# Two small attentions on one core: ScalarE, not VectorE, copies the turned row maxima into the queries' stack

## The chip, the cores and the metric

The program runs on one core of a Trainium2 chip. Its time is the device time of one execution in microseconds (us); the time shown for a kernel is the median of several executions. Five engines work at once, each through its own list in order: PE (TensorE), DVE (VectorE), ACT (ScalarE), POOL (GpSimd) and SP (SyncE, which only issues DMAs here). They wait for each other through semaphores.

## The reference, cut to what matters

Four layers follow each other on an input of 4 batches x 512 tokens x 128 channels. Each adds its result to x:

```python
x = x + _L0_attn_ref(_layernorm(x), ...)   # 1st attention: 16 heads of size 64, low-rank keys and values
x = x + _L0_ffn_ref(_layernorm(x), ...)    # a block with an attention of its own (the 2nd) and 8 experts, top 2
x = x + _L1_attn_ref(_layernorm(x), ...)   # 3rd attention
x = x + _L1_ffn_ref(_layernorm(x), ...)    # gated feed-forward
```

The 2nd and the 3rd attention have 16 heads of size 8. Per batch and head both compute

```python
scores = einsum('bqhd,bkhd->bhqk', q, k) / sqrt(8)
probs  = softmax(where(causal, scores, -inf))
out    = einsum('bhqk,bkhd->bqhd', probs, v)
```

The 2nd turns its queries and keys by a rotary embedding first; the 3rd does not.

## The kernel before, in words

**Stages.** The program has a first attention (A0, A1 in a loop, A2), the second (B0, then B1 three times written out, then B2), routing and experts (M0, M1), the third attention (C0, C1 three times, C2) and the last feed-forward (F0, F1). B1, B2, C1 and C2 hold one batch each: eight batches in all that the change touches. B0 and C0 are the work ahead of their first batch. B2 has the routing of the experts beside it, C2 the first layer norms of the feed-forward. The three C1 have, beside a batch, the normalisation and the q and k products of the next batch; the three B1 have the same and the rotation.

**A batch of a small attention.** It runs over 40 tiles of scores of 128x512 (keys down, queries across), 10 tiles to a group of 4 heads, so 4 groups. Step n of the loop takes tile n. In each step PE computes the scores of tile n into one of two banks (L1005), then a tile of *maxima*, the same products with the queries down, into one of four banks called `work` (L980, and L982 for the causal part). This tile is 15 steps ahead of the scores. ACT takes the exponential of tile n (L1561) into `PS`, POOL sets what is not causal in it to zero (L855), and PE multiplies tiles by the values (L1045), in three calls to a group: for its first four tiles at the group's step 7 from the start (counting 1), for the next four behind the first scores of the next group, for the last two behind its third. DVE reduces each tile of maxima to its row maxima in `MX` (L1822, L1826).

**The turned maxima.** The softmax's shift rides in the product itself: `QS`, the queries' stack, has 72 rows of query pieces and, in rows 96 to 107, the negated row maxima of its four heads in three bf16 pieces; `KS` has ones in the matching rows. In the sixth step of a group DVE splits the maxima of the *next* group into pieces (`split_maxima`, L1839 to L1842). In the eighth step (`n % GROUP_TILES == GROUP_TILES - 3`, with `GROUP_TILES` = 10) PE turns them into a `work` bank (`turn_max`, L991), and DVE copies the 12 rows to all four heads of the next group (`turned`, L1850): 12 partitions, 4 x 512 elements, bf16, source in PSUM. Before the first scores of a group PE waits until that copy has been made:

```python
if g > 0 and n % GROUP_TILES == 0:
    s.work.wait_copied(pe, b, f"turn{g}")
```

A batch has such a copy for groups 1, 2 and 3 (`turn1` to `turn3`) and, but for the last, one for group 0 of the next batch (`next_turn`), which PE waits for at the batch's very end. With `turn0` of B0 (made by DVE during A2) and of C0 there are 32 copies: 2, 24 between two groups of a batch, and 6 between batches.

**What sets the order.** Every engine's list is written out by the step loops: `attention` on DVE, `small_attention_of` on ACT and on PE. Nothing is planned by costs. Within a step, ACT first does the exponential (`small_exponential`), then at some steps takes finished values out (L1570, `small_take_out`), then what is done beside (`more`). At a batch's end it does that for group 3 and copies the next batch's values product into `VS` (L1542), which PE makes (L1266) behind its last L1045.

**In C1**, POOL splits the q and k of the next batch into pieces (L874, L876, L878) behind DVE's first piece (L2016), between the masks of two tiles. SP then writes the pieces to DRAM and reads them back as `QS` and `KS`, and the next batch's maxima wait for these reads.

## Time and profile before

| | |
|---|---|
| median of 3 runs | 1137.45 us (1137.05 to 1143.2) |
| profiled execution | 1132.56 us, its span 1130.8 us |
| PE busy | 956.8 us (85%) |
| DVE busy | 861.3 us (76%) |
| ACT busy | 585.9 us (52%) |
| POOL busy | 565.7 us (50%) |
| granted TensorE clock, mean | 0.922 |

The execution's own time lies 1.8 us above the span, which runs from its first to its last instruction. The stages of the change lie at 515 to 742 us (B1 and B2) and at 895 to 1090 us (C1 and C2). In a row, "x16" counts instructions, and what stands in brackets at a row's end is how long the engine had stood idle before it, and what released it.

### The profile page before, as it was taken

Reading aid. Unit: us, or ns where it says so; the run is one execution under the profiler, and the core shown is the slowest. Engines: PE = TensorE matmul, PEld = TensorE weight load, DVE = VectorE, ACT = ScalarE, POOL = GpSimd, SP = SyncE. Lnnn points to the kernel's source line nnn. Section 1 sums busy time; section 2 is a strip of 40 time slices with the busy share of each in tenths; the row PEclk is TensorE's granted clock in tenths of the full one; section 3 lists DMA queues with packets and bytes.
Section 4 is the critical chain, followed back from the end, with each engine's and each line's share of the span. In section 5 each row is a group of like instructions: output and inputs, shape, how many; then the busy total and the mean of one; then the engine's idle time right before and its main releaser. Section 6 shows DMA issues by size and latency. Waiting matters only on the chain.

```text
span 1130.8 us, 20110 instructions
## 1 busy us (share of the span) xinstructions
PE 956.8 (85%) x6316; PEld 641.7 (57%) x6348; DVE 861.3 (76%) x2224; ACT 585.9 (52%) x1042; POOL 565.7 (50%) x958
## 2 busy tenths in 40 slices
PE   6899999999999989987888888762993778888888
PEld 3477777777677767765444545332881434444535
DVE  4879977998799968997798989843114799897953
ACT  3467745774677545762445445442540345555551
POOL 2188727873787467872434343214706644453330
PEclk9999999999999989998998988855995899999999
DMA  5000000000000000623303032003312531313101
GB/s 152 1 2 1 1 1 1 0 0 0 1 0 0 0 20 14 123 64 112 101 23 100 22 101 69 1 10 30 73 43 57 122 91 33 101 36 95 35 1 38
DMA packets 60048, 47.41 MB, mean 42 GB/s; under 512 B 14292, under 2 KB 56376, under 8 KB 59960
## 3 DMA queue, kind: packets, MB, share of 16 engines
q1 hardware_dynamic: 57272, 41.81, 13.9%
q0 software_dynamic: 2688, 4.54, 2.6%
q8 instruction: 41, 0.67, 0.2%
q14 instruction: 47, 0.39, 0.1%
HBM read 33.11 MB, written 12.58 MB: 40 GB/s over the span
## 4 chain that ended last, share of the span: by engine, by line
PE 54%; DVE 27%; issue 7%; POOL 4%; ACT 3%; DMA 3%; SPq 2%; another core or an unknown queue 0%; DVEq 0%; ACTq 0%; POOLq 0%
PE work L971 9%; PE scores L1009 8%; PE values L1031 8%; PE work L980 6%; DVE MX L1826 6%; PE values L1045 5%; PE work L1158 3%; PE scores L1005 3%; PE values L1381 3%; PE scores L1010 2%; DVE QS L1850 2%; DVE sums L1873 2%; DVE MX L1822 2%; DVE stats L1776 1%; DMA KS<-k_pieces 1%
## 5 line engine op out<-in xcount | busy, mean ns | idle before, releaser
L1561 ACT ACTIVATE PS<-scores 128x512 f32<-128x512 f32 x320 | 186.4, 599 | 184.0 <-PE scores L1005 181.9
L855 POOL TENSOR_SCALAR_AFFINE_SELECT PS<-PS 128x256 f32<-128x256 f32 (+1 forms) x320 | 117.5, 375 | 223.5 <-ACT PS L1561 221.7
L847 POOL TENSOR_TENSOR PL<-full,PH 128x512 fp32r<-128x512 f32 x160 | 205.8, 1286 | 29.3 <-POOL full L835 29.1
L1826 DVE TENSOR_REDUCE MX<-work 128x1 f32<-128x512 f32 (+2 forms) x384 | 176.9, 502 | 35.9 <-PE work L982 35.3
L980 PE MATMUL work<-KS,QS 72*128 72x512 bf16 (+3 forms) x512 | 140.9, 315 | 18.1 <-DMA KS<-k_pieces 8.9
L1536 ACT ACTIVATE full<-scores 128x512 f32<-128x512 f32 x160 | 95.4, 597 | 113.1 <-PE scores L1010 79.2
L1005 PE MATMUL scores<-QS,KS 108*128 108x384 bf16 (+3 forms) x512 | 130.0, 317 | 21.9 <-DVE QS L1850 11.3
L1818 DVE CUSTOM_DVE_ANT_0 work<-work,causal 128x128 f32<-128x128 f32 (+3 forms) x256 | 119.8, 500 | 27.0 <-PE work L980 25.2
L835 POOL TENSOR_SCALAR_AFFINE_SELECT PH<-PH 128x256 fp32r<-128x256 f32 (+1 forms) x160 | 60.1, 376 | 139.2 <-ACT PH L1537 138.9
L1873 DVE RECIPROCAL sums<-sums 128x128 f32<-128x128 f32 x128 | 120.5, 942 | 0.0
L1045 PE MATMUL values<-PS,VS 128*32 128x512 f32 (+3 forms) x1024 | 97.3, 483 | 8.6 <-POOL PS L855 8.5
L982 PE MATMUL work<-causal,identb 128*128 128x128 bf16 x512 | 100.1, 227 | 0.0
L1009 PE MATMUL scores<-QH,latH 128*128 128x128 f32 (+3 forms) x256 | 95.8, 374 | 2.5 <-DVE latL L1965 2.5
L1031 PE MATMUL values<-PH,VH 128*128 128x128 f32 (+3 forms) x256 | 93.5, 426 | 2.4 <-POOL PH L835 1.7
L1537 ACT ACTIVATE PH<-scores 128x512 fp32r<-128x512 f32 x160 | 94.8, 593 | 0.0
L1005 PEld LDWEIGHTS scores<-QS,KS 108*128 108x128 bf16 x512 | 42.3, 101 | 83.1 <-ACT PS L1561 42.2
L1009 PE MATMUL scores<-QL,latH 128*128 128x128 f32 (+3 forms) x256 | 83.5, 326 | 0.0
L1009 PE MATMUL scores<-QH,latL 128*128 128x128 f32 (+3 forms) x256 | 83.3, 325 | 0.0
L980 PEld LDWEIGHTS work<-KS,QS 72*128 72x128 bf16 x512 | 51.8, 101 | 48.7 <-DMA KS<-k_pieces 11.0
L1869 DVE TENSOR_TENSOR yT<-yT,sums 128x128 f32<-128x128 f32 x128 | 72.0, 563 | 1.3
L1031 PE MATMUL values<-PL,VH 128*128 128x128 f32 (+3 forms) x256 | 67.7, 325 | 3.5 <-POOL PL L847 3.5
L1010 PE MATMUL scores<-MT,selb 128*128 128x384 bf16 (+3 forms) x224 | 68.0, 303 | 0.0
(221 smaller groups left out, 2082.3 us busy)
## 6 DMA issues: line engine op xcount, KB each, us to landing
QS<-q_pieces SPq DMA_DIRECT2D x93, 96.0 KB
KS<-k_pieces SPq DMA_DIRECT2D x93, 96.0 KB
k_pieces<-piece SPq DMA_DIRECT2D x40, 128.0 KB, 2.4
q_pieces<-piece SPq DMA_DIRECT2D x24, 128.0 KB, 2.4
W<-in_w SPq DMA_DIRECT2D x1, 2048.0 KB, 8.1
exp_out<-sums SPq DMA_DIRECT2D x8, 256.0 KB, 2.3
rows_home<-yT SPq DMA_DIRECT2D x4, 256.0 KB, 2.3
out<-X SPq DMA_DIRECT2D x4, 256.0 KB, 2.3
```

What stands on the lines that cost most here:

```text
L847: nc.gpsimd.tensor_tensor(PL[:, n % P_RING, :], full[:, n % FULL_RING, :], PH[:, n % P_RING, :].bitcast(F32), ALU.subtract).then_inc(s.low ...
L855: nc.gpsimd.affine_select(blocks, blocks, [[0, blocks.shape[1]], [1, P]], ALU.is_ge, nought, base=0, channel_multiplier=-1).then_inc(s.cau ...
L971: pe.matmul(work[s.work.bank(name)][:, :], lhsT, rhs, start=True, stop=True).then_inc(s.work.ready.sem, 1)
L980: last = pe.matmul(bank[:, c:c + w], q(h, i * P, (i + 1) * P), k(h, 0, w), start=True, stop=added)
L1005: last = pe.matmul(bank[:, c:c + w], passes[0][1](h, q0, q0 + P), passes[0][0](h, q0, q0 + w), start=True, stop=True)
L1009: pe.matmul(bank[:, c:c + w], key(h, q0, q0 + P), q(h, q0, q0 + w), start=k == 0, stop=False)
L1031: last = pe.matmul(pv[use % PV_BANKS][0:block.shape[1], T - w:T], block, part[:, n % P_RING, c:c + w], start=first, stop=final, skip_group ...
L1045: last = pe.matmul(pv[g % PV_BANKS][row:row + COLS, T - w:T], VS[:, j, h, :], PS[:, slot, c:c + w], start=j == 0, stop=j == 2, skip_group_ ...
L1561: nc.scalar.activation(PS[:, n % PS_RING, :], st[n % ST_BANKS][:, :], ACT.Exp, scale=HD_S ** -0.5).then_inc(s.probs.sem, 1)
L1818: last = v.tensor_tensor_reduce(src[:, c:c + w], src[:, c:c + w], causal[:, T - w:T], 1.0, -3e38, ALU.add, ALU.max, MX[:, g % 2, i, h % GR ...
L1826: last = v.tensor_reduce(MX[:, g % 2, i, h % GROUP:h % GROUP + 1], src[:, c:c + w], AX_X, ALU.max, negate=True)
L1873: v.reciprocal(sums[:, p % 2, tokens], sums[:, p % 2, tokens]).then_inc(s.inverse.sem, 1)
```

## The change

ACT makes all 32 copies, by a new function `turned_rows`, and DVE none. ACT's copy stands behind the exponential of the group's ninth tile (`n % GROUP_TILES == GROUP_TILES - 2`), one step later than DVE's copy stood in DVE's own list, and ahead of the exponential of the tenth. What waits for the copy, and what PE, POOL and SP do, is the same. The first attention (`s.high is not None`) keeps its copy on DVE.

```diff
+            def turned_rows(s, name, g):
+
+                s.work.wait_ready(act, 0, name)
+                rows = bank(s, name)[:, :].bitcast(BF16)[SHIFT_ROW:SHIFTED, 0:T].rearrange("p (o t) -> p o t", o=1)
+                nc.scalar.activation(QS[SHIFT_ROW:SHIFTED, GROUP * g:GROUP * g + GROUP, :],
+                                     rows.to_broadcast([SHIFTED - SHIFT_ROW, GROUP, T]), ACT.Copy).then_inc(free(s, name), 1)
+
+            def small_attention_of(s, b, more, is_last=False):
                 for n in range(STEPS + 1):
                     if n < ST_TILES:
                         small_exponential(s, b, n)
+                    g = n // GROUP_TILES + 1
+                    if n < ST_TILES and n % GROUP_TILES == GROUP_TILES - 2:
+                        if g < GROUPS:
+                            turned_rows(s, f"turn{g}", g)
+                        elif not is_last:
+                            turned_rows(s, "next_turn", 0)
                     for g in range(GROUPS):
                         if pv_step(group_calls(g) - 1) + 1 == n:
                             small_take_out(s, b, g)
...
+                if n == ST_TILES - 2:
+                    turned_rows(B0, "turn0", 0)
...
+            turned_rows(C0, "turn0", 0)
             small_values(C0, 0)
...
             def turned(s, b, name, g):
                 s.work.wait_ready(dve, b, name)
                 src = bank(s, name)[:, :].bitcast(BF16)
-                if s.high is None:
-
-                    rows = src[SHIFT_ROW:SHIFTED, 0:T].rearrange("p (o t) -> p o t", o=1)
-                    last = v.tensor_copy(QS[SHIFT_ROW:SHIFTED, GROUP * g:GROUP * g + GROUP, :],
-                                         rows.to_broadcast([SHIFTED - SHIFT_ROW, GROUP, T]))
-                else:
-                    last = v.tensor_copy(MT[:, g % 2, :], src[:, 0:T])
-                last.then_inc(free(s, name), 1)
+                v.tensor_copy(MT[:, g % 2, :], src[:, 0:T]).then_inc(free(s, name), 1)
...
-                        if g < GROUPS and n % GROUP_TILES == GROUP_TILES - 3:
+                        if s.high is not None and g < GROUPS and n % GROUP_TILES == GROUP_TILES - 3:
                             turned(s, b, f"turn{g}", g)
...
-                        if following is not None and n == ST_TILES - 3:
+                        if s.high is not None and following is not None and n == ST_TILES - 3:
                             turned(s, b, "next_turn", 0)
```

ACT's list in the first batch of the second attention, from its start to the values of group 0, before (L1643 is the next batch's turned tokens, L1570 the values of a group):

```order
L1561 ACTIVATE PS<-scores 128x512 x7
L1643 ACTIVATE hT<-work,ln 128x512
L1561 ACTIVATE PS<-scores 128x512 x7
L1570 ACTIVATE yT<-values 128x512
L1561 ACTIVATE PS<-scores 128x512 x10
L1570 ACTIVATE yT<-values 128x512
```

and now (L1576 is the copy):

```order
L1561 ACTIVATE PS<-scores 128x512 x7
L1656 ACTIVATE hT<-work,ln 128x512
L1561 ACTIVATE PS<-scores 128x512 x2
L1576 ACTIVATE QS<-work 12x2048
L1561 ACTIVATE PS<-scores 128x512 x5
L1570 ACTIVATE yT<-values 128x512
L1561 ACTIVATE PS<-scores 128x512 x5
L1576 ACTIVATE QS<-work 12x2048
```

The copy has come between the ninth and the tenth exponential of each group.

ACT's list at the end of that batch, before (L1542 is the values product of the next batch):

```order
L1561 ACTIVATE PS<-scores 128x512 x6
L1570 ACTIVATE yT<-values 128x512
L1542 ACTIVATE VS<-work 128x64x8
L1561 ACTIVATE PS<-scores 128x512 x4
L1542 ACTIVATE yT<-work 128x512
```

and now:

```order
L1561 ACTIVATE PS<-scores 128x512 x5
L1576 ACTIVATE QS<-work 12x2048
L1561 ACTIVATE PS<-scores 128x512
L1570 ACTIVATE yT<-values 128x512
L1542 ACTIVATE VS<-work 128x64x8
L1561 ACTIVATE PS<-scores 128x512 x4
```

Here the copy stands ahead of the batch's fortieth and last exponential.

DVE's list around the second boundary between groups in the same batch, before:

```order
L1842 TENSOR_TENSOR MS<-MR,MS 128x4x4
L1826 TENSOR_REDUCE MX<-work 128x1 x2
L1892 RECIPROCAL inv<-work 128x16
L1896 TENSOR_TENSOR yT<-work,inv 128x4x32
L1826 TENSOR_REDUCE MX<-work 128x1
L1850 COPY QS<-work 12x2048
L1822 TENSOR_REDUCE MX<-work 128x2
```

and now (the same instructions have other line numbers):

```order
L1858 TENSOR_TENSOR MS<-MR,MS 128x4x4
L1842 TENSOR_REDUCE MX<-work 128x1 x2
L1902 RECIPROCAL inv<-work 128x16
L1906 TENSOR_TENSOR yT<-work,inv 128x4x32
L1842 TENSOR_REDUCE MX<-work 128x1
L1838 TENSOR_REDUCE MX<-work 128x2
```

The copy has left DVE's list, and nothing else in it has moved.

## Rows read from the trace of the kernel before

**Rows 1.** The page: busy time, and the chain that ended last, by engine.

```profile
PE 956.8 (85%) x6316; PEld 641.7 (57%) x6348; DVE 861.3 (76%) x2224; ACT 585.9 (52%) x1042; POOL 565.7 (50%) x958
PE 54%; DVE 27%; issue 7%; POOL 4%; ACT 3%; DMA 3%; SPq 2%; another core or an unknown queue 0%; DVEq 0%; ACTq 0%; POOLq 0%
```

**Rows 2.** Waits, whole program: engine line <- releaser: total us, times, longest us.

```profile
PEld scores L1005 <- DVE QS L1850: 14.3, 16, 1.0
PE scores L1005 <- DVE QS L1850: 11.3, 16, 0.8
```

**Rows 3.** Groups by line and form: busy us, mean ns | idle before.

```profile
L1850 DVE COPY QS<-work 12x2048 bf16<-12x2048 bf16 x32 | 39.4, 1230 | 1.5 <-PE work L991 0.6
L1561 ACT ACTIVATE PS<-scores 128x512 f32<-128x512 f32 x320 | 186.4, 599 | 184.0 <-PE scores L1005 181.9
L1542 ACT ACTIVATE QS<-work 72x512 bf16<-72x512 f32 x4 | 2.4, 592 | 7.9 <-PE work L1469 7.8
L1542 ACT ACTIVATE M<-work 128x128 f32<-128x128 f32 x8 | 1.8, 280 | 0.8 <-PE work L1166 0.6
```

**Rows 4.** Timeline, first batch of B1, second boundary: start us, us, what.

```profile
544.98 0.60 ACT L1561 ACTIVATE PS<-scores 128x512 f32<-128x512 f32 x1 [1.62 <-PE scores L1005]
546.25 0.60 ACT L1561 ACTIVATE PS<-scores 128x512 f32<-128x512 f32 x1 [0.67 <-PE scores L1005]
...
546.05 1.23 DVE L1850 COPY QS<-work 12x2048 bf16<-12x2048 bf16 x1
...
544.32 0.40 PE L991 MATMUL work<-identb,MS 128*128 128x128 bf16 x4 [1.32 <-DVE MS L1842]
...
547.34 0.39 PE L1005 MATMUL scores<-QS,KS 108*128 108x512 bf16 x1 [0.79 <-DVE QS L1850]
```

**Rows 5.** Timeline, C2, first boundary between groups.

```profile
1057.90 1.16 ACT L1561 ACTIVATE PS<-scores 128x512 f32<-128x512 f32 x2 [0.68 <-PE scores L1005]
...
1057.87 1.23 DVE L1850 COPY QS<-work 12x2048 bf16<-12x2048 bf16 x1
...
1059.16 0.39 PE L1005 MATMUL scores<-QS,KS 108*128 108x512 bf16 x1 [0.39 <-DVE QS L1850]
```

**Rows 6.** Timeline, end of the second batch of B1: ACT, POOL, PE.

```profile
623.14 1.32 ACT L1561 ACTIVATE PS<-scores 128x512 f32<-128x512 f32 x2 [1.06 <-PE scores L1005]
624.77 0.60 ACT L1561 ACTIVATE PS<-scores 128x512 f32<-128x512 f32 x1 [0.31 <-PE scores L1005]
...
625.44 0.41 POOL L855 TENSOR_SCALAR_AFFINE_SELECT PS<-PS 128x256 f32<-128x256 f32 x1 [0.50 <-ACT PS L1561]
...
625.01 1.53 PE L1045 MATMUL values<-PS,VS 128*32 128x384 f32 x24
626.47 1.16 PE L1266 MATMUL work<-small,hT 128*128 128x128 f32 x8
```

**Rows 7.** Timeline, second batch of C1, behind the first boundary: POOL, PE.

```profile
957.77 1.16 POOL L874 TENSOR_TENSOR sums<-H,piece 128x512 f32<-128x512 f32 x1 [2.00 <-DVE piece L2016]
...
960.79 0.84 POOL L855 TENSOR_SCALAR_AFFINE_SELECT PS<-PS 128x256 f32<-128x256 f32 x2
...
958.98 1.07 PE L971 MATMUL work<-hT,small 128*128 128x512 f32 x2
961.26 0.62 PE L1045 MATMUL values<-PS,VS 128*32 128x256 f32 x5 [1.20 <-POOL PS L855]
```

**Rows 8.** Four stretches: length, busy us (instructions) of PE, PEld, DVE, ACT, POOL; PEclk.

```profile
697.40:706.30 8.90, 8.70 (x69) 4.64 (x67) 8.70 (x27) 5.86 (x11) 3.30 (x7) 0.81 0.11 31
725.60:735.00 9.40, 3.36 (x32) 0.99 (x30) 9.16 (x16) 4.06 (x8) 2.98 (x5) 0.84 0.00 0
970.80:976.50 5.70, 5.64 (x42) 2.20 (x43) 3.30 (x7) 2.11 (x4) 0.91 (x4) 0.70 0.74 178
983.50:987.70 4.20, 4.13 (x43) 1.97 (x44) 3.35 (x9) 2.13 (x4) 0.93 (x4) 1.00 0.50 135
```

**Rows 9.** The chain that ended last, third batch of C1: start us, us, what.

```profile
1024.99 3.25 DMA KS<-k_pieces
```

More of the change, by code:

```diff
@@ L1570, in small_take_out @@
                 nc.scalar.activation(yS[:, g % 2, :], pv[g % PV_BANKS][:, :], ACT.Copy).then_inc(s.y.sem, 1)
-            def small_attention_of(s, b, more):
+            def turned_rows(s, name, g):
[4 more added lines that the diff above has]
+            def small_attention_of(s, b, more, is_last=False):
                 for n in range(STEPS + 1):
@@ L1663, in more_last @@
                     beside(n)
-                small_attention_of(last, 0, more_last)
+                small_attention_of(last, 0, more_last, True)
                 copy(last, 0, "yT", yN)
@@ L1877, in first_maximum @@
                 if name == "turn0":
-                    turned(s, 0, name, 0)
+                    if s.high is not None:
+                        turned(s, 0, name, 0)
                 else:
@@ L2084, in before_second @@
                     split_maxima(B0, 0, b_step, 0, "max")
-                if n == ST_TILES - 3:
-                    turned(B0, 0, "turn0", 0)
             attention(A2, 0, step, 1, before_second, None)
```

## The prediction, made before the kernel ran

> **What bounds the kernel now.** I read the page first: busy time and the chain that ended last, by engine [rows 1]. PE is busy 85% of the span and holds 54% of the chain; DVE is busy 76% and holds 27%; ACT is busy 52% and holds 3%. The reader is to see that DVE's time matters in places, and that ACT has room on average but is not asked for it on average. Then the waits: PE's first scores of a group stood waiting for DVE's copy 16 times, 11.3 us in all on PE, 14.3 us at its weight loads [rows 2]. In the timeline of such a boundary [rows 4], DVE splits the maxima, PE turns them (to 544.72), DVE reduces, divides, reduces, and copies from 546.05 to 547.28, and PE starts the next group at 547.34 after 0.79 us of nothing. At these places the copy is on the path. So the question is not who has room, but when ACT's copy would end.
>
> **The size of the new copy.** DVE's copy takes 1.230 us each time, 39.4 us in all [rows 3]. No row shows ACT on 2048 elements. Its 512-element forms take 0.592 to 0.599 us, its 128-element form 0.280 us, and the number of partitions (128 or 72) or a bf16 target changes nothing [rows 3]. So 384 elements more cost about 0.32 us, and 2048 cost 0.597 + 1536 x 0.32/384 = 1.88 us. Bounds: 1.23 us, if it reads bf16 as fast as DVE does, and 4 x 0.597 = 2.39 us, if each head pays a start of its own. I take 1.88, since it follows two sizes of the same operation. The Trainium skill (ScalarE: Activation LUTs, "What ACT_TABLE_LOAD costs") gives an ACTIVATE with immediate operands 186 ns + 0.833 ns an element, in bf16 as in fp32; by that the copy is 1.89 us, an estimate from the page. The same page ("Rules for kernel authors") says to use VectorE, not ScalarE, for operations this simple; the row of DVE's copy, 0.65 us shorter, agrees, and that rule speaks against this change.
>
> Consecutive exponentials overlap by 0.04 us (two take 1.16 [rows 5]), so ACT's copy ends 1.88 - 0.04 = 1.84 us behind the end of the ninth exponential. PE's turning is always done by then (544.72 against 545.58 [rows 4]).
>
> **The boundaries between groups (24).** Before, DVE's copy ended some time behind the end of the ninth exponential. I call that the gap. It is 547.28 - 545.58 = 1.70 us in the first batch of B1 [rows 4]: ACT's copy would end 0.14 later than DVE's. In C2 the ninth exponential ends at about 1058.50 and the copy at 1059.10, a gap of 0.60 [rows 5]: ACT is 1.24 later. I read the gap for all 24. In 17, PE started its scores 0.05 us behind the copy's end, so there the difference is PE's own delay, 1.84 less the gap.
> - Of these, six in B1 (0.14 three times, 0.93 twice, 0.71), two and two in the first two batches of C1 (0.13 or 0.14 each), one in the last C1 (0.93) and the first two of C2 (1.24, 0.49) have nothing on another engine beside them: together **+6.2 us**. Rows 4 are the first of them, rows 5 the last but one.
> - At the first boundary of the three B1 batches PE came 0.6 to 0.9 us after the copy, for other work. There 1.84 less the gap less that slack leaves 0.40, 0.31 and 0.31: **+1.0 us**.
> - DVE's work after a boundary gets nothing from the 1.23 us in these cases: it then waits for PE's next maxima anyway.
>
> **Where DVE itself is the path.** In B2 DVE is busy 8.70 of 8.90 us behind the first boundary and 9.16 of 9.40 behind the third [rows 8], with the routing. PE's delay hides under it, and DVE is 1.23 earlier each time; the second boundary gives +0.24: **-2.2 us**. Behind the first boundary in C1, the last two tiles of the group are masked only after POOL's pieces of q, which wait for DVE; PE stands 1.20 us for POOL [rows 7]. DVE's pieces come 0.6 to 1.0 us earlier now, but PE arrives 0.8 to 0.9 later: the first two batches gain 0.7 and 0.3. In the third the chain runs through POOL, SP and the stack's DMA, which lands at 1028.24 [rows 9]: it gains 0.6, and the delay of that batch's second boundary, 0.87, hides in it. C2's third is alike, 0.3. Together **-1.9 us**.
>
> **Between batches (6).** Here PE does not wait for the copy. But ACT's copy stands ahead of the fortieth exponential. The ninth of the group ends at 624.46 [rows 6]; the fortieth runs 624.77 to 625.37, POOL masks it to 625.85, and PE's last eight products with the values start at 625.90, without a stop. Now: copy 624.42 to 626.30, exponential 626.26 to 626.86, mask 626.93 to 627.34, and PE starts at 627.39, 1.49 later. PE has only the values product and the next batch behind it, in order. Nothing hides it: 6 x 1.5 = **+9.0 us**. Half that if PE's clock and order leave slack elsewhere; it is the term I would look at first.
>
> The same delay of the tenth exponential within a batch costs nothing: behind the next group's first scores PE has maxima and 16 products with the values before it needs that bank. The two `turn0` copies lie in A2 and C0: DVE saves up to 1.23 us at the end of A2, ACT's last exponentials there come up to 1.84 later; I take 0. ACT's Copy needs no table of its own: copies lie among the exponentials now.
>
> **The sum**: 6.2 + 1.0 - 2.2 - 1.9 + 9.0 = 12.1 us. On the profiled execution, 1132.56 us, that is 1144.7. The median of the runs shown is 1137.45, 4.9 above that execution, and the change does not touch the difference: **1149.5 us**. With the copy at 1.23 us every boundary is 0.65 us earlier: the 17 come out near -1, the batch ends at 6 x 0.85 = +5, B2, C1 and C2 with A2 near -8, in all about -4. With 2.39 us, each of about 22 places is 0.51 later: +23.
>
> **Rivals.**
> - *The clock falls too.* PE stands up to 2 us at a boundary now, not 0.8. The granted clock over 5.7 us behind one boundary was 0.70, between its levels of 1.2 and 2.4 GHz, after such a stop; the like stretch elsewhere, at 1.00, took 4.2 us [rows 8]: 1.5 us each. For: B has such stretches already. Against: of the boundaries in C, most kept 1.00 through the same stop. At 4 to 8 more boundaries: +6 to +12, so 1155 to 1162.
> - *The copy is quicker on ACT.* At the DVE's own rate the sum is -4 and the time 1133 to 1139: no change. For: bf16 in and out, 12 partitions. Against: ACT's rows show no dependence on either.
> - *Faster.* DVE holds 27% of the chain, and 17 of its copies lie on it, 17 x 1.23 = 21 us. If the copy ended on ACT by the time PE has done its maxima, PE's 11.3 us of waits [rows 2] would go, and the second half of DVE's pay in B2: 1122 to 1130. It needs ACT's copy to end about 0.8 us ahead of DVE's, so to take some 0.3 us at the mean gap of 1.07; it decides below about 1 us.
> - *That the copy isn't where it says*: ACT's list has it behind the ninth exponential of every group, so I give this nothing.
>
> **Chances.** The forecast as worked out 0.58 (its own range 1143 to 1156); the clock 0.14; the quick copy 0.20; faster 0.08. 0.5% of this time, 5.7 us, is about what a measurement of this kernel can tell from no change. Slower by more: the clock and nearly all of the forecast, 0.70. Within: 0.22. Faster: 0.08. The range leaves out the faster case and the far end of the clock: 1137 to 1162.
>
> **What would show it.** Each step has its row in the changed profile: the copy's mean (1.88 us; it fails below 1.5); PE's wait at L1005 for the copy, now ACT's, on 17 to 24 of 24 boundaries and about 1 to 2 us each; a wait of PE's L1045 for POOL at the six batch ends, some 1.5 us; PE's busy time unchanged but for the clock, which should stay near 0.92. I am wrong if the copy ends before PE needs it, or if PE's delay at the batch ends is made up by DVE, which waits there less than it seems.

## The result

The changed kernel takes 1154.4 us (median of 4 runs, 1150.3 to 1157.2), the kernel before 1137.3 beside it: a ratio of 1.0137, with 95% interval 1.0105 to 1.0169. Timed again, below, it was 1.0158 (1.0124 to 1.0192). So it is slower by 15.6 to 18.0 us, where 12.1 were forecast. (A ratio is taken from all fast executions of both kernels and is not the quotient of the two medians.) The profiled execution took 1154.3 us (span 1152.6, granted clock 0.917) against 1132.6 (1130.8, 0.922) before: 21.8 us more, in part because the execution profiled before was one of its kernel's fastest.

The page of the changed kernel, busy time and the chain that ended last, to be held against [rows 1]:

```profile
PE 967.1 (84%) x6316; PEld 644.5 (56%) x6348; DVE 827.1 (72%) x2192; ACT 644.3 (56%) x1074; POOL 565.2 (49%) x958
PE 58%; DVE 17%; issue 8%; ACT 7%; POOL 4%; DMA 3%; SPq 2%; another core or an unknown queue 1%; ACTq 0%; POOLq 0%; DVEq 0%
```

DVE gave up 34 us of busy time, ACT took on 58, and the time went up. PE's busy time rose by 10 with the same instructions. ACT's share of the chain rose from 3% to 7%. The new copy in the groups by line (busy us, mean ns of one | idle before), against the DVE copy of [rows 3]:

```profile
L1576 ACT ACTIVATE QS<-work 12x2048 bf16<-12x2048 bf16 x32 | 59.8, 1869 | 9.9 <-PE work L991 9.2
```

And the waits (engine line <- releaser: total us, times, longest us), against [rows 2]:

```profile
DVE MX L1842 <- PE work L982: 88.3, 69, 4.5
PE scores L1005 <- ACT QS L1576: 25.5, 21, 2.0
```

PE stands 25.5 us for the copy where it stood 11.3, and DVE stands 88.3 us for PE's maxima. In the trace of before that last wait was 35.3 us:

```profile
DVE MX L1826 <- PE work L982: 35.3, 33, 2.4
```

Most of what DVE was given are longer waits; where it is the path, it did gain (B2's last group, below).

**A boundary.** The timeline of the second batch of B1 at its second boundary (start us, us, what, and in brackets the wait before it), as [rows 4] for the first batch:

```profile
603.18 0.60 ACT L1561 ACTIVATE PS<-scores 128x512 f32<-128x512 f32 x1 [1.62 <-PE scores L1005]
603.80 1.87 ACT L1576 ACTIVATE QS<-work 12x2048 bf16<-12x2048 bf16 x1
605.69 1.27 ACT L1561 ACTIVATE PS<-scores 128x512 f32<-128x512 f32 x2
...
605.72 0.61 PE L1005 MATMUL scores<-QS,KS 108*128 108x512 bf16 x1 [0.58 <-ACT QS L1576]
```

The copy starts 0.02 us behind the ninth exponential's end (603.78), ends at 605.67, and PE's first scores start at 605.72, 1.94 us behind that exponential.

**The end of a batch.** The same batch where it ends, as [rows 6]:

```profile
629.61 0.60 ACT L1561 ACTIVATE PS<-scores 128x512 f32<-128x512 f32 x1
630.23 1.87 ACT L1576 ACTIVATE QS<-work 12x2048 bf16<-12x2048 bf16 x1
632.12 0.60 ACT L1561 ACTIVATE PS<-scores 128x512 f32<-128x512 f32 x1
...
632.78 0.41 POOL L855 TENSOR_SCALAR_AFFINE_SELECT PS<-PS 128x256 f32<-128x256 f32 x1 [2.11 <-ACT PS L1561]
...
630.75 1.07 PE L1045 MATMUL values<-PS,VS 128*32 128x384 f32 x16
633.24 0.64 PE L1045 MATMUL values<-PS,VS 128*32 128x256 f32 x8 [1.42 <-POOL PS L855]
```

The 24 products that ran in one piece before are now 16 and 8, with 1.42 us of nothing between them, while the fortieth exponential stands behind the copy.

**Group by group.** The time from one group's first scores (the load of their weights) to the next one's is the measure that tells most. Where a group has the full clock throughout it mostly repeats to 0.02 us from execution to execution (the largest difference is 0.20, 12.96 and 13.16 us in the kernel before). An equal mean clock below 1 is not enough: it matters where in the group the low clock lies. One first group of B1 took 17.77 us in one execution of the changed kernel and 16.67 in another, both at 0.90. Windows of the second batch of C1, its four groups (length, busy us (instructions) of PE, PEld, DVE, ACT, POOL; PEclk; share of the DMA engines, GB/s). Before:

```profile
943.43:956.27 12.84, 10.33 (x85) 6.63 (x84) 11.67 (x36) 6.78 (x13) 4.53 (x10) 1.00 0.08 22
956.27:970.85 14.58, 10.50 (x94) 5.20 (x91) 13.16 (x30) 6.67 (x12) 9.83 (x17) 1.00 0.27 73
970.85:983.56 12.71, 10.97 (x88) 5.16 (x88) 10.09 (x26) 6.24 (x11) 3.64 (x10) 0.87 0.41 97
983.56:995.25 11.69, 11.51 (x120) 6.37 (x121) 10.51 (x24) 6.80 (x12) 3.61 (x10) 1.00 0.28 77
...
726.85:744.28 17.43, 8.65 (x51) 2.46 (x51) 14.64 (x30) 12.09 (x25) 4.36 (x9) 0.65 0.00 0
...
515.80:744.30 228.50, 186.73 (x1474) 99.15 (x1473) 196.35 (x523) 113.10 (x201) 83.94 (x185) 0.88 0.20 55
894.20:1086.60 192.40, 160.41 (x1421) 85.75 (x1419) 163.95 (x419) 105.06 (x187) 79.65 (x181) 0.98 0.22 59
```

After:

```profile
959.67:973.50 13.83, 10.56 (x85) 6.68 (x83) 11.98 (x38) 8.59 (x14) 4.54 (x10) 1.00 0.01 1
973.50:987.38 13.88, 10.39 (x90) 5.17 (x90) 12.31 (x28) 7.96 (x13) 9.19 (x16) 1.00 0.28 76
987.38:998.71 11.33, 9.49 (x88) 4.88 (x88) 8.96 (x24) 7.97 (x13) 3.64 (x10) 1.00 0.47 113
998.71:1012.00 13.29, 11.68 (x119) 6.36 (x120) 8.04 (x20) 9.13 (x14) 4.01 (x11) 1.00 0.29 85
...
742.70:757.54 14.84, 9.71 (x51) 2.62 (x52) 12.23 (x23) 12.40 (x25) 4.18 (x9) 0.55 0.00 0
...
513.60:757.50 243.90, 191.72 (x1473) 99.45 (x1471) 179.94 (x508) 140.52 (x216) 83.95 (x184) 0.87 0.20 54
905.40:1107.20 201.80, 165.75 (x1420) 88.28 (x1419) 148.36 (x403) 132.26 (x202) 79.63 (x181) 0.95 0.22 58
```

The fourth group holds a batch's end: 11.69 became 13.29, +1.60, with PE just as busy. The first boundary's delay shows in the first group, +0.99, and 0.70 of it comes back in the second. The fifth row of each is B2's last group, where DVE is the path: 17.43 became about 14.8. The last two rows of each are the two small attentions whole (B1 with B2, C1 with C2): +15.4 and +9.4, 24.8 us; the rest of the program gave 3.0 back. Of these, 2.2 lie ahead of the first scores, which start at 515.78 and 513.61 us; in two executions of the kernel before they start at 515.78 and 518.18, so this much is also the difference between executions.

### The profile page after: what moved, and what is told of

Read it like the earlier page. It is cut to its first block, busy times and chain, and to the rows that moved or that the text cites. A ratio compares the mean times of both kernels' runs of the same rounds, so it can differ in the third digit from the quotient of the medians.

```text
span 1152.6 us, 20110 instructions
## 1 busy us (share of the span) xinstructions
PE 967.1 (84%) x6316; PEld 644.5 (56%) x6348; DVE 827.1 (72%) x2192; ACT 644.3 (56%) x1074; POOL 565.2 (49%) x958
## 4 chain that ended last, share of the span: by engine, by line
PE 58%; DVE 17%; issue 8%; ACT 7%; POOL 4%; DMA 3%; SPq 2%; another core or an unknown queue 1%; ACTq 0%; POOLq 0%; DVEq 0%
PE work L971 10%; PE scores L1009 8%; PE values L1031 8%; PE work L980 6%; PE values L1045 6%; PE scores L1005 4%; ACT QS L1576 4%; PE work L1158 3%; PE values L1381 2%; DVE MX L1842 2%; PE scores L1010 2%; DMA KS<-k_pieces 1%; DVE sums L1882 1%; PE work L982 1%; DMA k_pieces<-piece 1%
## 5 line engine op out<-in xcount | busy, mean ns | idle before, releaser
L1842 DVE TENSOR_REDUCE MX<-work 128x1 f32<-128x512 f32 (+2 forms) x384 | 179.7, 504 | 89.3 <-PE work L982 88.3
L1005 PE MATMUL scores<-QS,KS 108*128 108x384 bf16 (+3 forms) x512 | 133.0, 323 | 32.3 <-ACT QS L1576 25.5
L980 PE MATMUL work<-KS,QS 72*128 72x512 bf16 (+3 forms) x512 | 144.2, 321 | 15.1 <-DMA KS<-k_pieces 6.6
L1045 PE MATMUL values<-PS,VS 128*32 128x512 f32 (+3 forms) x1024 | 101.4, 497 | 12.8 <-POOL PS L855 12.7
L980 PEld LDWEIGHTS work<-KS,QS 72*128 72x128 bf16 x512 | 52.5, 103 | 46.2 <-DVE yT L1906 9.0
```

What stands on the lines that cost most here:

```text
L980: last = pe.matmul(bank[:, c:c + w], q(h, i * P, (i + 1) * P), k(h, 0, w), start=True, stop=added)
L1005: last = pe.matmul(bank[:, c:c + w], passes[0][1](h, q0, q0 + P), passes[0][0](h, q0, q0 + w), start=True, stop=True)
L1045: last = pe.matmul(pv[g % PV_BANKS][row:row + COLS, T - w:T], VS[:, j, h, :], PS[:, slot, c:c + w], start=j == 0, stop=j == 2, skip_group_ ...
L1842: last = v.tensor_reduce(MX[:, g % 2, i, h % GROUP:h % GROUP + 1], src[:, c:c + w], AX_X, ALU.max, negate=True)
```

## The experiments

Each is compared with the kernel before on the same chip; "own cost" below is the sum over groups of equal or nearly equal granted clock.

**The batch ends back on DVE.** The changed kernel, with the copies at the six batch ends as before:

```diff
-                        if g < GROUPS:
-                            turned_rows(s, f"turn{g}", g)
-                        elif not is_last:
-                            turned_rows(s, "next_turn", 0)
+                    if g < GROUPS and n % GROUP_TILES == GROUP_TILES - 2:
+                        turned_rows(s, f"turn{g}", g)
...
-                        if s.high is not None and following is not None and n == ST_TILES - 3:
+                        if following is not None and n == ST_TILES - 3:
                             turned(s, b, "next_turn", 0)
```

> The change, but the six copies at the ends of the batches (next_turn) are DVE's again; ACT keeps the 24 between groups and the two turn0. Theory of the three terms (the copy's end sets PE's start between groups; the fortieth exponential sets PE's last products at a batch's end; DVE gives back a few us where it is the path): in the changed kernel a batch end took 4.50 us from the end of the ninth exponential to the next batch's first scores, before 2.89, so six ends are worth 1.61 x 6 = 9.7 us. This kernel should lie 9.7 us under the changed one, at +4 to +8 us against before (ratio 1.004 to 1.007), with the six ends at 2.9 us again and the 24 boundaries unchanged at 1.94 us or more. Rival, the clock: PE's longer stands at the 24 boundaries cost the granted clock, and the batch ends only shift it; then most of the loss stays, +12 us or more (ratio over 1.010), and the time at half clock in the small attentions stays over that of before by some 10 us.

Measured: 1.0110 (1.0086 to 1.0135), +12.5 us: above the 1.004 to 1.007 expected, and where the rival of the clock had it. Fourth groups are back at 11.69 us (one, at a clock of 0.87, took 13.25); the other groups are those of the changed kernel where the clock is the same. The rival's second sign, 10 us more at 1.2 GHz, came too (76 us in the two small attentions, against 65), but a second execution of the kernel before has 87, as shown below, so it proves nothing.

**Only the batch ends on ACT.** The kernel before, with `next_turn` alone moved:

```diff
+                    if n == ST_TILES - 2 and not is_last:
+                        turned_rows(s, "next_turn", 0)
```

> The complement: only the six copies at the batch ends are ACT's, behind the ninth exponential; the 24 between groups and the two turn0 stay with DVE. Three terms: +9.7 us against before (ratio about 1.0085), each end at 4.50 us instead of 2.89, PE's L1045 waiting for POOL there. If the two kernels' losses add up to that of the changed one (about +15.6 us), the terms are independent. Rival, that PE's delay at an end is made up inside the next batch, where DVE is often the path (the first group of B1 and of C1 starts with norms on DVE): the ends show 4.50 in the trace, but the time is within 3 us of before.

Measured: 1.0107 (1.0082 to 1.0132), +12.2 us (9.3 to 15.0). Five of the six ends take 13.29 us instead of 11.69 (the sixth 14.90, at a clock of 0.89), and no other group differs by more than 0.1 us at full clock. So this half of the change costs 6 x 1.60 = 9.6 us, inside the interval. The batch ends are a cost by themselves and nothing on DVE pays them back. The two halves measure 24.7 together, the whole 15.6 to 18.0, so they don't simply add. The own costs come to 17.3 - 9.6 = 7.7 for the first and 9.6 for the second (the sum is worked out in the next section): the second lies within its interval, the first below its own, 9.8 to 15.4. What the record says of that rest is in the next section.

**DVE copies a piece earlier.** The kernel before, with DVE's copy ahead of the row maxima of the same step:

```diff
+                        g = n // GROUP_TILES + 1
+                        early = s.high is None and g < GROUPS and n % GROUP_TILES == GROUP_TILES - 3
+                        if early:
+                            turned(s, b, f"turn{g}", g)
                         if not is_next:
...
-                        if g < GROUPS and n % GROUP_TILES == GROUP_TILES - 3:
+                        if not early and g < GROUPS and n % GROUP_TILES == GROUP_TILES - 3:
```

> The kernel before, with one instruction moved: in a group's eighth step DVE makes the copy ahead of that step's row maxima, not behind them (24 copies; the six at the ends stay). If the end of the copy is what PE's first scores wait for, the copy ends about 0.6 us earlier (one reduction of 0.60 to 0.69 us), PE has the scores and maxima of step ten done at about 0.8 us before the old end, so the 17 boundaries gain up to 0.6 us each outside B2: -8 us, ratio about 0.993. Rival: the row maxima that now come later free their bank later, PE stands for that bank instead, and the time is that of before (ratio 1.000) with a wait of PE's L980 for DVE's reduction in place of the wait for the copy. DVE's total stays the same, so a theory by which DVE's load matters, and not the moment of the copy, also says 1.000.

Measured: 1.0054 (1.0029 to 1.0078), +6.1 us, above both what was expected (0.993) and its rival (1.000). The timeline of that kernel at the third boundary of B1's second batch:

```profile
619.48 1.23 DVE L1850 COPY QS<-work 12x2048 bf16<-12x2048 bf16 x1 [0.50 <-PE work L991]
620.74 0.69 DVE L1826 TENSOR_REDUCE MX<-work 128x1 f32<-128x512 f32 x1
...
620.76 0.39 PE L1005 MATMUL scores<-QS,KS 108*128 108x512 bf16 x1 [0.20 <-DVE QS L1850]
621.49 0.39 PE L980 MATMUL work<-KS,QS 72*128 72x512 bf16 x1 [0.33 <-DVE MX L1826]
```

PE now stands 0.20 us for its scores, where the kernel before had 0.70 at this boundary (at second boundaries it is 0.19 instead of 0.79), but the reduction that the copy overtook frees a bank 0.7 us later, and PE's maxima stand 0.33 for it. The second groups of B1 fell from 14.29 to 13.70 us, and the ends of batches rose from 11.69 to 12.19, as the overtaken reduction now falls into the last group. Such gains and losses come to about nothing. What makes the kernel slower are the third groups of B1: 44.6 us together, against 39.2 and 40.4 in two executions of the kernel before. They are taken up below, behind the filling products.

**ACT copies behind the eighth exponential.** The changed kernel, one step earlier:

```diff
-                    if n < ST_TILES and n % GROUP_TILES == GROUP_TILES - 2:
+                    if n < ST_TILES and n % GROUP_TILES == GROUP_TILES - 3:
```

> The change, with ACT's copies in groups and at batch ends one exponential earlier, behind the eighth and ahead of the ninth (turn0 unchanged). PE's turning ends 0.26 to 0.9 us ahead of the ninth exponential's end. So the copy then starts when PE has turned, ends 1.87 us later, and the ninth exponential, whose bank PE's first scores of the next group need, ends 0.6 behind it: the first scores start about 2.5 us behind the end of the turning, against 2.8 in the changed kernel: 0.3 us less at some 22 places and the same at the ends, -5 to -7 us against the changed kernel, +9 to +12 against before (ratio 1.008 to 1.010). PE's wait at L1005 is then for the exponential, not for the copy. Rival: the order doesn't matter, only that ACT has 2.4 us to do between turning and first scores, and the ratio stays at 1.0137.

Measured: 1.0124 (1.0091 to 1.0156), +14.1 us, not to be told from the changed kernel; 1.008 to 1.010 was expected. At the second boundary of B1's second batch the copy, again 1869 ns, starts at 606.79, as soon as PE has turned the maxima, and ends 1.91 us behind the turning instead of 2.75. But the ninth exponential now stands behind it, and PE's first scores need the bank that this one reads:

```profile
609.42 0.59 PE L1005 MATMUL scores<-QS,KS 108*128 108x512 bf16 x1 [0.84 <-ACT PS L1561]
```

From turning to scores it is 2.67 us instead of 2.80 at six boundaries, and between 2.78 and 3.07 at fifteen of the others. At two first boundaries of B1, where the copy frees the bank of a product (next section), it is 2.92 instead of 3.76. Batch ends take 13.07 instead of 13.29, but the one third group of C1 at full clock 11.79 instead of 11.33. Moving the whole copy by one place on ACT's list changes little.

**Both kernels again, one more execution each.**

> The kernel before once more, for a second trace. If the granted clock is a matter of chance from one execution to the next, the time at half clock in the two small attentions (65 us of 418 in the first trace) differs from run to run by 10 us or more, and where a group of ten tiles has the same time at half clock as in the first trace, its length is the same within 0.1 us. If the clock's pattern is fixed by the kernel, both traces show half clock at the same groups. The first trace (1132.56 us) lies under all but one of the kernel's timed runs (median 1138.4), so by the first theory this one should show some 5 to 10 us more at half clock.

> The changed kernel once more, for a second trace: where neither trace has half clock in a group, I expect the group's length within 0.1 us of the first trace's, so that the change's own cost can be added up group by group apart from the clock. From the first traces of before and after that sum is about 18 us (three B1 batches at 3.9, C1 1.6, 2.0 and 1.2, C2 1.6, B2 about 0), against a time 21.8 us longer between these two traces; the rest, some 4 us, should be clock, and this run should come out near 1152 us.

Measured: 1142.5 and 1165.4 us, the second far above the 1152 expected. The windows of the two small attentions, of the kernel before again:

```profile
518.20:751.80 233.60, 190.28 (x1473) 100.19 (x1471) 196.82 (x523) 113.21 (x201) 83.59 (x184) 0.86 0.19 52
900.80:1096.60 195.80, 165.19 (x1420) 87.66 (x1420) 164.23 (x419) 105.34 (x187) 80.07 (x181) 0.95 0.22 59
...
927.10:939.82 12.72, 10.97 (x88) 5.21 (x88) 10.10 (x26) 6.24 (x11) 3.64 (x10) 0.87 0.35 98
```

The last row is the third group of C1's first batch, which in the first execution was:

```profile
920.51:931.74 11.23, 9.45 (x88) 4.87 (x88) 10.18 (x26) 6.21 (x11) 3.64 (x10) 1.00 0.42 109
```

The two small attentions of the changed kernel again:

```profile
515.40:758.90 243.50, 193.04 (x1474) 100.02 (x1473) 179.86 (x508) 140.79 (x216) 85.84 (x185) 0.86 0.20 54
907.30:1119.50 212.20, 175.37 (x1422) 91.68 (x1421) 148.96 (x403) 132.99 (x202) 79.69 (x182) 0.90 0.20 54
```

The same kernel before, in another execution, is 8.5 us longer in these two stretches, at a clock of 0.86 and 0.95 where it had 0.88 and 0.98. In the third group of C1's first batch, 12.72 us at 0.87 against 11.23 at 1.00, the instructions are the same; the clock is not.
**Products in PE's stands.** Three 512-wide products into the bank that PE's next scores overwrite, ahead of its wait at the first scores of a batch's third and fourth group (16 places), in the kernel before; four in the changed one:

```diff
+                if s.high is None and g > 1 and n % GROUP_TILES == 0:
+                    pe.wait_ge(s.probs.sem, s.probs.at(b, max(n - ST_BANKS + 1, 0)))
+                    for _ in range(3):
+                        pe.matmul(st[n % ST_BANKS][:, 0:512], identb[:, :], causal[:, :],
+                                  start=True, stop=True)
```

> The kernel before, with three products more on PE (128x512 bf16, constants, into the bank of scores that is written next anyway, 0.65 us) where it stands for the copy ahead of the first scores of groups 2 and 3, as soon as that bank is free; 16 places. The results are unchanged. Theory that stands of PE of 0.8 us at these places are what brings the half clock in the group behind them: less time at half clock in the two small attentions (under 60 us), and a ratio of 0.992 to 0.998. Rival, that the stands at these places have no part in the clock: the time at half clock stays at 65 to 80 us, and the ratio is 1.000 to 1.003 (where the stand is shorter than 0.65 us, in C2 and B2, the products cost 0.2 to 0.4 us each).

> The changed kernel, with four such products (0.87 us) at the same 16 places, where PE now stands 1.0 to 1.7 us for ACT's copy. Theory that the longer stands bring more half clock, and that this is part of the change's cost: the time at half clock in the small attentions falls from 84 us to below 75, and the ratio against before from 1.0137 to 1.008 to 1.011. Rival, that the cost is the waits alone: the stands are as long as before, only filled, and the ratio stays at 1.0137 or a little over it.

Measured: 1.0057 (1.0029 to 1.0085) and 1.0154 (1.0115 to 1.0192); 0.992 to 0.998 and 1.008 to 1.011 were expected. Groups of full clock keep their length (14.30, 11.69, 12.54 in the first; 14.48, 13.29, 10.16 in the second), so there the products hide in the stands. At the low clock they don't everywhere: at B2's second boundary it is 4.10 us from turning to scores in the first kernel, instead of 2.81. In the second kernel the clock did rise, as expected: its two small attentions have 66 us at 1.2 GHz, where three executions of the changed kernel have 83 to 111, and its six executions have a mean granted clock of 0.926, against values between 0.916 and 0.921 in the two series of the changed kernel. The time did not fall with it.

**Where it went: the third groups of B1.** In their sixth step PE begins the maxima of the *next* batch (L980), whose stack `KS` comes by DMA. PE's waits for it over the whole program, in the kernel before with filling products:

```profile
PE work L980 <- DMA KS<-k_pieces: 14.6, 8, 3.2
```

Before they were 8.9 and 6.5 us (two executions), with DVE's earlier copy 11.9, in the changed kernel 6.6, 6.6 and 6.9, and with filling products in it 14.7. The third group of B1's third batch, cut where these maxima start, before:

```profile
657.34:665.21 7.87, 7.75 (x48) 2.95 (x48) 4.23 (x9) 2.99 (x6) 1.17 (x4) 0.59 0.57 164
665.21:670.53 5.32, 4.53 (x40) 2.59 (x41) 5.12 (x14) 3.26 (x6) 2.44 (x6) 1.00 0.37 81
```

and with the filling products:

```profile
661.82:669.82 8.00, 4.84 (x48) 2.32 (x49) 4.64 (x10) 3.82 (x7) 2.00 (x6) 0.91 0.57 164
669.82:677.43 7.61, 7.50 (x42) 3.81 (x43) 4.45 (x12) 2.35 (x4) 1.56 (x4) 0.64 0.20 54
...
669.82 0.61 PE L980 MATMUL work<-KS,QS 72*128 72x512 bf16 x1 [3.16 <-DMA KS<-k_pieces]
```

The maxima start 7.9 to 8.0 us into the group either way, since the DMA lands then. Before, PE spent these 7.9 us mostly at the low clock and stood 0.40 us; at nearly full clock it did the same work, stood 3.16 us, and the low clock came behind the stand, where PE is the path: 7.61 us for the rest instead of 5.32. So it is not the mean of the clock that counts but where the low stretch falls. The three groups sum to 39.2 and 40.4 us before, 44.6 with DVE's earlier copy, 44.1 with filling products, 41.7 to 43.0 in the changed kernel and 48.2 with filling products in it. The two variants of the kernel before have 3.7 to 5.4 us more in these groups than it has, most of their 6.1 and 6.5. This is read from one execution of each variant, and no experiment moved the DMA: that the filled stands lead to the low clock further on is not shown.

**The first head apart.** PE's first scores of a group read one head of the stack. So the copy is cut: 512 columns that PE's scores wait for, by a semaphore of their own, and the 1536 others that it waits for one tile later. With ACT at the boundaries (and the batch ends on DVE), as an edit of the changed kernel:

```diff
-                if g > 0 and n % GROUP_TILES == 0:
-
+                if g > 0 and n % GROUP_TILES == 0 and s.high is None:
+                    pe.wait_ge(first_head, (GROUPS - 1) * batch_no[id(s)] + g)
+                elif g > 0 and n % GROUP_TILES == (s.high is None):
                     s.work.wait_copied(pe, b, f"turn{g}")
...
-                nc.scalar.activation(QS[SHIFT_ROW:SHIFTED, GROUP * g:GROUP * g + GROUP, :],
-                                     rows.to_broadcast([SHIFTED - SHIFT_ROW, GROUP, T]), ACT.Copy).then_inc(free(s, name), 1)
+                h = GROUP * g
+                if g > 0:
+                    nc.scalar.activation(QS[SHIFT_ROW:SHIFTED, h:h + 1, :], rows, ACT.Copy).then_inc(first_head, 1)
+                    h += 1
+                nc.scalar.activation(QS[SHIFT_ROW:SHIFTED, h:GROUP * g + GROUP, :],
+                                     rows.to_broadcast([SHIFTED - SHIFT_ROW, GROUP * g + GROUP - h, T]), ACT.Copy).then_inc(free(s, name), 1)
```

> ACT copies between groups (24) and the two turn0; DVE the six at the batch ends, as in e1. New: between groups ACT copies the next group's first head alone (12x512, 0.60 us), and PE's first scores wait for that only; a second copy (12x1536, 1.45 us) does the other three, and the second scores wait for it. Theory that the end of the copy alone sets PE's start: PE's first scores start not 1.94 us behind the ninth exponential's end but 0.65 us, or when PE is free (about 1.0 at second boundaries); over the 17 boundaries where before waited, 0.3 to 0.8 us earlier than before. DVE stays free of 24 copies. Against before: 8 to 11 us less at the boundaries, 2 to 4 back at B1's first boundaries where a product waits for the bank that the second copy frees: ratio 0.993 to 0.998. Against e1 (1.011) it would be 1.5% less. Rival, by which the position in ACT's list is what costs (the tenth exponential comes 2.1 us late, and PE's second scores need it): ratio above 1.005.

Measured: **0.9977 (0.9957 to 0.9997)**, within the 0.993 to 0.998 expected: by the ratio 2.6 us faster than before (0.3 to 4.9, so only just clear of no change; the medians are 1134.95 and 1138.56 us), and 1.3% faster than the same kernel with the copy in one piece, timed in another series. Timeline of that kernel at the second boundary of C1's second batch:

```profile
974.61 0.60 ACT L1565 ACTIVATE PS<-scores 128x512 f32<-128x512 f32 x1 [0.87 <-PE scores L1009]
975.24 0.59 ACT L1582 ACTIVATE QS<-work 12x512 bf16<-12x512 bf16 x1
975.73 1.43 ACT L1584 ACTIVATE QS<-work 12x1536 bf16<-12x1536 bf16 x1
977.19 2.31 ACT L1565 ACTIVATE PS<-scores 128x512 f32<-128x512 f32 x4
...
976.02 0.38 PE L1009 MATMUL scores<-QS,KS 108*128 108x512 bf16 x1
```

PE's scores start with no wait, 0.8 us behind the ninth exponential's end (975.21) instead of 1.94. Its waits over the whole program, against 25.5 us on 21 places:

```profile
PE scores L1009 <- ACT QS L1582: 4.1, 9, 0.7
```

This is the proof by removal: PE's stand for the end of the copy was what the boundaries cost, as the same bytes on the same engine, cut in two, cost nothing on balance. At B1's first boundaries the product at L974 (L971 before) still waits for the second part, three times and 2.3 us in all. And the gain is not even over the stages: C1 with C2 took 187.4 us in this execution, against 192.4 and 195.8 before, but B1 with B2 237.2, against 228.5 and 233.7, with B1's three third groups at 46.2.

**The same cut on DVE, and on both.** The cut with all copies on DVE, shown here; and with the first boundary of each batch on DVE, the others on ACT:

```diff
...
+                    h = GROUP * g
+                    if name[:4] == "turn" and g > 0:
+                        v.tensor_copy(QS[SHIFT_ROW:SHIFTED, h, :], src[SHIFT_ROW:SHIFTED, 0:T]).then_inc(first_head, 1)
+                        h += 1
...
```

> The kernel before, all 32 copies DVE's as there; between groups the copy is in two parts, the first head alone (12x512, by 1230 less 3/4 of its elements' time about 0.45 us) and then three heads (about 0.95 us), and PE's first scores wait for the first part alone. DVE has 24 x 0.16 us = 4 us more to do. Theory of the copy's end: PE starts 0.8 us earlier at 13 to 17 places, where DVE's slack behind the boundary (it waits 0.45 and 0.38 us for PE's maxima in the traces) lets some 0.65 remain: 6 to 9 us less, ratio 0.992 to 0.995. Rival, that DVE is the path through such a group and PE only comes to wait later: ratio 1.000 to 1.005, with PE's time from a group's start to the next DVE split grown by what the start gained.

> Mixed: the first boundary of each batch is DVE's copy in two parts (as g2), the second and third ACT's in two parts (as g1), the batch ends DVE's whole copy, the turn0 ACT's. By the measured groups, ACT's copy cost nothing at C1's second boundaries (and little at the third), and cost most at B1's first, where a product needs the bank, and at the ends. So this takes each engine where it was cheap: 0.8 us earlier starts at all second and third boundaries with DVE free of 16 copies there. Expected ratio 0.990 to 0.996, the lowest of the three; the time at half clock in the small attentions stays in the 65 to 90 us seen so far. Rival, that such gains are eaten by more half clock as in the earlier variants of the kernel before (both 0.5% slower without any group of their own longer): ratio 1.000 to 1.005.

Measured: 0.9992 (0.9963 to 1.0022) and 0.9991 (0.9971 to 1.0012), neither to be told from before, nor surely from the one above; 0.992 to 0.995 and 0.990 to 0.996 were expected. On DVE the pieces take 0.430 and 0.954 us, and two of the second groups of B1 fall from 14.29 to 13.49. But PE now waits 17.1 and 17.7 us for the DMA of `KS`, and the third groups of B1 sum to 42.1 and 49.9 us, against 39.2 and 40.4: in the mixed kernel they alone take back some 10 us. Once PE asks for a quarter of the copy first, no difference between the engines could be measured.

**The changed kernel timed again.**

> The changed kernel timed again in more rounds. Added up group by group from groups that are free of half clock or have the same of it, its own cost is about 17 us: the ratio should then be 1.015, and with the additional time at half clock of its traces (19 and 24 us more than the traces of before, at 1.0 to 1.6 us for each 3.4) up to 1.020. If instead the parts e1 and e2 (1.011 and 1.0107) simply add, 1.022. If the first timing was right to its middle, 1.0137.

Measured: 1.0158 (1.0124 to 1.0192), 1157.9 us in 6 runs against 1138.0 in 11, near the 1.015 that the groups gave.

## Why the prediction was right and where it was short

The direction, the places and the mechanism were those forecast, and 1154.4 lies in the range. The sum was short: 12.1 us, against 15.6 and 18.0. Own costs by the groups, each pair at equal or near equal clock, the shortest of each kernel where executions differ:

| | forecast | groups |
|---|---|---|
| B1, first groups (3) | +1.0 | 3 x 1.0 = +3.0 |
| B1, second and third groups (6) | +3.0 | 3 x 0.19 + 1.24 + 0.9 + 0.7 = +3.4 |
| batch ends (6) | +9.0 | 6 x 1.60 = +9.6 |
| B2 | -2.2 | -1.4 |
| C1, without its ends | -0.1 | +1.1 |
| C2 | +1.4 | +1.6 |
| sum | +12.1 | +17.3 |

Forecasts by region are the prediction's terms put together: in C1, 4 x 0.13 + 0.93 - 0.7 - 0.3 - 0.6; in C2, 1.24 + 0.49 - 0.3. The third groups of B1 can be held against each other more closely behind the point where the DMA of `KS` lets PE go on: at full clock that part took 5.09, 5.09 and 5.31 us before and 6.07 to 6.08 now. B2's entry is the least certain: no two executions of its second group are alike (15.80 us at 0.82 and 15.75 at 0.89 before, 17.89 and 17.81 at 0.77 in the changed kernel), and -0.5 for it is taken from the kernel with the batch ends on DVE, 15.22 at 0.92. B2 as a whole was 1.4 us longer in the first pair of executions and 1.1 shorter in the second.

- **The copy**: 1.88 forecast, 1.869 measured in 32 copies; behind the ninth exponential 1.84 forecast, 1.89 measured. By the Trainium skill (ScalarE: Activation LUTs, "What ACT_TABLE_LOAD costs") an ACTIVATE with immediate operands takes 186 ns + 0.833 ns an element, an estimate of 1.89 us for 2048, and the trace agrees. The same page of the Trainium skill ("Rules for kernel authors") sends `relu`, `max`, `min`, `add` and `mul` to VectorE and not ScalarE; the prediction put the copy with them, and for the copy in one piece the runs bear that out (1.0137 and 1.0158). With the first head cut off, the kernel with ACT was no slower (0.9977) than the one with DVE (0.9992). The rival of a quick copy fell with this row, and the faster case with it.
- **The boundaries where PE waited for the copy**: right, PE's scores start 1.94 behind the ninth exponential in 21 of 24 cases, 1.89 forecast.
- **The first boundaries of B1, the step that failed most** (3.0 us measured, 1.0 forecast): I took PE's slack there, 0.6 to 0.9 us of other work, for cover. But that other work is the product of the next batch's queries at L971, and it writes the very bank that the copy reads. The timeline of B1's second batch there:

```profile
588.79 1.87 ACT L1576 ACTIVATE QS<-work 12x2048 bf16<-12x2048 bf16 x1
590.71 1.12 PE L971 MATMUL work<-hT,small 128*128 128x512 f32 x2 [0.77 <-ACT QS L1576]
591.67 0.38 PE L1005 MATMUL scores<-QS,KS 108*128 108x512 bf16 x1
```

 Who waited for the copy's line, in the list of its waiters:

```profile
  PE work L971: 2.1, 3
```

 PE stands 0.77 ahead of the product, and the scores come 0.96 after it starts. The copy not only feeds the scores, it frees a bank, and I followed one of the two: +1.0 each, not 0.3 to 0.4.
- **The batch ends**: the mechanism was right to the instruction, 1.49 forecast and 1.60 measured. The copy's start and the fortieth exponential's lay 0.02 us behind their forerunners, where I had them overlap by 0.04; twice 0.06 is the difference.
- **The gains behind the first boundaries in C1**: mis-sized. I had -0.7 and -0.3 for the first two batches, with +0.13 each for their second boundaries. The two groups together moved -0.15 and +0.28 at equal clock: PE's own delay at the boundary, 0.86 and 0.99, is paid in full, and of DVE's earlier pieces 1.01 and 0.71 come back. The third batch paid 0.6 us net without its end, about what its terms gave (0.93 - 0.6), if not by the same groups.
- **B2**: -1.4, not -2.2. The last group gave 2.6 to 2.8 at once, more than both of DVE's gains in the sum, but the first and third paid 0.9 and 1.0 us.
- **The two turnings of `turn0`**, taken as 0: the end of A2 (from PE's turning to B1's first scores) took 21.8 to 23.4 us in six executions with DVE's copy and 19.9 to 22.3 in eight with ACT's. The means lie 1.0 us apart, but the ranges overlap.
- **The clock**: I gave it a chance of 0.14 as the cause of a further 6 to 12 us. It moves the time that much from execution to execution in both kernels. The own costs give 17.3 us for the change, within both intervals measured, and need no clock.
- **What is left open**: with the batch ends back on DVE the own costs give 7.7 us, where 9.8 to 15.4 were measured. The six executions of that kernel had a mean granted clock of 0.913, the 17 of the kernel before beside them 0.919, which is about 16 us more at 1.2 GHz. An estimate from the group above, where some 3.3 us at 1.2 GHz cost 1.49 us, makes that up to 7 us, enough for the rest. But whether the change of order lowers the clock, or these executions had it by chance, was not settled.

## What to carry to other kernels

Before giving a copy to the engine with room, ask when it ends there and who waits for its end, not how busy each engine is; and follow all that its end releases, the bank that it frees as well as the tile that it fills. Then ask how much of it the waiter needs first: cutting the first head off took most of PE's wait away, and on ACT was worth more (1.3%) than the choice of engine for the cut copy (not measurable). Then ask what the waiter meets next: time won ahead of a DMA that has not landed is only a longer wait for it. Compare executions stage by stage at equal clock, since two profiles of the kernel before differ by 8.5 us in its two small attentions; and cut a group where a DMA holds it, as a low clock ahead of that point costs little and behind it costs in full.

## What the chip showed that I had not expected

- What a stretch at the low clock costs depends on who is the path. Where PE is, it costs 1.5 us or so: the third group of C1's first batch took 11.23 us at 1.00 and 12.72 at 0.87. In the windows of the changed kernel, the end of C1's first batch, to be held against that of its second above (13.29 at 1.00), and two second groups of B1:

```profile
944.76:959.67 14.91, 13.30 (x120) 6.87 (x120) 8.14 (x20) 9.18 (x14) 4.01 (x11) 0.89 0.28 74
...
531.95:546.43 14.48, 11.65 (x94) 5.65 (x93) 12.58 (x28) 7.72 (x13) 9.18 (x16) 0.99 0.16 42
652.46:666.95 14.49, 11.85 (x94) 5.74 (x93) 12.49 (x28) 7.72 (x13) 9.18 (x16) 0.95 0.16 43
```

 The batch end loses 1.62 us at 0.89. The second groups have the same length at 0.99 and 0.95, as DVE and the copy set it.
- Which groups get the low clock changes between executions of one kernel: the third group of C1's first batch had 1.00 in one and 0.87 in the other.
- ACT's time for a copy of bf16 from PSUM on 12 partitions is 0.590 us for 512 columns, 1.427 for 1536 and 1.869 for 2048; the exponential of 512 fp32 columns on 128 partitions takes 0.599. DVE's copies take 0.430, 0.954 and 1.230: it has the larger lead on long copies, and only 0.16 us on the first head.
